# Last attention's way out, norm, gate and scatter merged into one stage; attention biases added to x by GpSimd

## The diff under test

Both attention stages get the bias of the output projection, load it spread over all partitions, and GpSimd adds it to x, one tile of 128 tokens for each of the 16 groups of heads. The bias matmul and the row of ones go from `residual_stage`, which now serves the first cross attention only. `route_stage` takes `attended` and Wo and does the last attention's way out, the norm, the gate, the choice and the scatter batch by batch. TensorE keeps the normalised and turned x in SBUF for the gate. The two best of eight are found by VectorE's max and max_index on the logits, and the share of the second comes from one exponential of the difference. A running count per expert (`taken`) replaces the scan over all tiles. The table of tiles is made after the last batch, as before.

```diff
-def attention_stage(nc, name, q_parts, k_parts, v_sb, attended, rep, ident, masks=None):
+def attention_stage(nc, name, q_parts, k_parts, v_sb, attended, rep, ident, masks=None, x=None, bias=None):
...
+            if bias is not None:
+                sp.dma_start(bias_sb[:], bias.partition_broadcast(P)).then_inc(bias_loaded, 16)
...
+                if bias is not None:
+                    if i == 0:
+                        pool.wait_ge(bias_loaded, 16)
+                    nc.gpsimd.tensor_tensor(x[:, i], x[:, i], bias_sb[:], op=ALU.add).then_inc(biased, 1)
...
+            if bias is not None:
+                pool.wait_ge(biased, TT)
...
-def residual_stage(nc, name, x, x_t, ident, attended, wo, bo):
+def residual_stage(nc, name, x, x_t, ident, attended, wo):
...
-                    nc.tensor.matmul(to, ones[:], bo_sb[:], start=True, stop=False)
                     for k in range(KC):
                         last = nc.tensor.matmul(to, att_t[:, b % 2, k, sc * P:(sc + 1) * P], wo_sb[:, k],
-                                                start=False, stop=(k == KC - 1))
+                                                start=(k == 0), stop=(k == KC - 1))
...
-def route_stage(nc, name, x, x_t, gate_w, order, counting, routed, y, table):
+def route_stage(nc, name, x, ident, attended, wo, gate_w, counting, routed, y, table):
...
+                sp.wait_ge(normed, (b + 1) * SC)
+                sp.dma_start(y[b * S:(b + 1) * S].rearrange("(c p) d -> p c d", p=P), rows[:, 0, chunks(b), 0:D])\
+                  .then_inc(y_stored, 16)
...
+            for b in range(B):
+                pool.wait_ge(normed, (b + 1) * SC)
+                pool.wait_ge(copied, b + 1)
+                pool.wait_ge(shares_done, 2 * b + 2)
+                pool.wait_ge(slots_done, b + 1)
+                for t in range(b * SC, (b + 1) * SC):
+                    for choice in range(2):
+                        nc.gpsimd.indirect_dma_start(
+                            routed, bass.IndirectOffsetOnAxis(ap=slot[:, t, choice:choice + 1].bitcast(U32), axis=0),
+                            rows[:, choice, t], None).then_inc(routed_done, 16)
             pool.wait_ge(routed_done, 16 * 2 * TT)
...
+            def way_out(b):
+                pe.wait_ge(att_kept, b + 1)
+                if b:
+                    pe.wait_ge(summed, b * SC)
+                for sc in range(SC):
+                    to = ps[:, OUT + sc // 2, sc % 2 * D:(sc % 2 + 1) * D]
+                    for k in range(KC):
+                        last = nc.tensor.matmul(to, att_t[:, b % 2, k, sc * P:(sc + 1) * P], wo_sb[:, k],
+                                                start=(k == 0), stop=(k == KC - 1))
+                    if sc % 2:
+                        last.then_inc(out_ready, 1)
...
+            def turn_normed(b):
+                if b:
+                    pe.wait_ge(x_kept, b)
+                for sc in range(SC):
+                    t = b * SC + sc
+                    pe.wait_ge(normed, t + 1)
+                    for k in range(KC):
+                        last = nc.tensor.transpose(ps[:, KEEP + k, sc * P:(sc + 1) * P], rows[:, 0, t, k * P:(k + 1) * P], ident[:])
+                last.then_inc(x_turned, 1)
+
+            def ask(b):
+                pe.wait_ge(x_kept, b + 1)
+                if b:
+                    pe.wait_ge(logits_kept, b)
+                for sc in range(SC):
+                    for k in range(KC):
+                        last = nc.tensor.matmul(ps[:, LOGITS, sc * E1:(sc + 1) * E1], x_t[:, b % 2, k, sc * P:(sc + 1) * P], w_sb[:, k],
+                                                start=(k == 0), stop=(k == KC - 1))
+                last.then_inc(logits_ready, 1)
+
+            def place(b):
+
+                pe.wait_ge(chosen_done, b + 1)
+                if b:
+                    pe.wait_ge(slots_done, b)
+                to = ps[:, PLACE, 0:SC * E1]
+                nc.tensor.matmul(to, earlier[:], chosen[:].rearrange("p c e -> p (c e)"), start=True, stop=False)
+                nc.tensor.matmul(to, ones[:], taken[:, chunks(b)].rearrange("p c e -> p (c e)"), start=False, stop=True)\
+                  .then_inc(placed, 1)
...
+            turn_attended(0)
+            pe.wait_ge(loaded, 16)
+            way_out(0)
+            turn_attended(1)
+            pe.wait_ge(gate_loaded, 32)
+            pe.wait_ge(numbered, 4)
+            for b in range(B):
+                if b + 1 < B:
+                    way_out(b + 1)
+                turn_normed(b)
+                ask(b)
+                if b + 2 < B:
+                    turn_attended(b + 2)
+                place(b)
+            pe.wait_ge(slots_done, B)
...
+            def normalise(b):
+                act.wait_ge(moments_done, (b + 1) * SC)
+                nc.scalar.activation(rstd[:, chunks(b)], moments[:, chunks(b), 1], ACT.Sqrt, bias=eps[:, 0:1]).then_inc(root_done, 1)
+                act.wait_ge(scaled, 2 * b + 2)
+                for sc in range(SC):
...
+            def keep_normed(b):
+                act.wait_ge(x_turned, b + 1)
+                if b >= 2:
+                    act.wait_ge(logits_ready, b - 1)
+                nc.scalar.activation(x_t[:, b % 2], ps[:, KEEP:KEEP + KC], ACT.Copy).then_inc(x_kept, 1)
+                act.wait_ge(normed, (b + 1) * SC)
+                nc.scalar.activation(rows[:, 1, chunks(b), 0:D], rows[:, 0, chunks(b), 0:D], ACT.Copy).then_inc(copied, 1)
+                act.wait_ge(logits_ready, b + 1)
+                nc.scalar.activation(logits[:, chunks(b)], ps[:, LOGITS, 0:SC * E1].rearrange("p (c e) -> p c e", e=E1), ACT.Copy)\
+                  .then_inc(logits_kept, 1)
+
+            def weigh(b):
+                act.wait_ge(apart, b + 1)
+                nc.scalar.activation(odds[:, chunks(b)], odds[:, chunks(b)], ACT.Exp).then_inc(odds_done, 1)
+
...
+            for b in range(B):
+                keep_normed(b)
+                if b + 2 < B:
+                    keep_attended(b + 2)
+                if b + 1 < B:
+                    normalise(b + 1)
+                weigh(b)
...
+            def choose(b):
+
+                dve.wait_ge(logits_kept, b + 1)
+                for t in range(b * SC, (b + 1) * SC):
+                    last = nc.vector.max(best[:, t], logits[:, t])
+                then_wait(last)
+                nc.vector.tensor_tensor(odds[:, chunks(b)], best[:, chunks(b), 1], best[:, chunks(b), 0], op=ALU.subtract)\
+                  .then_inc(apart, 1)
+                for t in range(b * SC, (b + 1) * SC):
+                    last = nc.vector.max_index(found[:, t], best[:, t], logits[:, t])
+                then_wait(last)
+                then_wait(nc.vector.tensor_copy(found_f[:, chunks(b)], found[:, chunks(b), 0:2]))
+                then_wait(nc.vector.tensor_tensor(picked[:], found_f[:, chunks(b)].unsqueeze(3).to_broadcast([P, SC, 2, E1]),
+                                                  numbers[:, 0:E1].unsqueeze(1).unsqueeze(1).to_broadcast([P, SC, 2, E1]),
+                                                  op=ALU.is_equal))
+                if b:
+                    dve.wait_ge(placed, b)
+                then_wait(nc.vector.tensor_tensor(chosen[:], picked[:, :, 0], picked[:, :, 1], op=ALU.add))
+                for sc in range(SC):
+                    t = b * SC + sc
+                    last = nc.vector.tensor_tensor(taken[:, t + 1], taken[:, t], chosen[:, sc], op=ALU.add)
+                    if sc + 1 < SC:
+                        then_wait(last)
+                last.then_inc(chosen_done, 1)
+                dve.wait_ge(odds_done, b + 1)
+                then_wait(nc.vector.tensor_scalar_add(total[:, chunks(b)], odds[:, chunks(b)], 1.0))
+                then_wait(nc.vector.reciprocal(total[:, chunks(b)], total[:, chunks(b)]))
+                dve.wait_ge(numbered, 4)
+                nc.vector.tensor_copy(rows[:, 0, chunks(b), D], total[:, chunks(b)]).then_inc(shares_done, 1)
+                nc.vector.tensor_tensor(rows[:, 1, chunks(b), D], odds[:, chunks(b)], total[:, chunks(b)], op=ALU.mult)\
+                  .then_inc(shares_done, 1)
+                dve.wait_ge(placed, b + 1)
+                dve.wait_ge(chosen_done, b + 1)
+                then_wait(nc.vector.tensor_tensor(
+                    picked[:], picked[:], ps[:, PLACE, 0:SC * E1].rearrange("p (c e) -> p c e", e=E1).unsqueeze(2)
+                    .to_broadcast([P, SC, 2, E1]), op=ALU.mult))
+                then_wait(nc.vector.tensor_reduce(slot_f[:, chunks(b)], picked[:], axis=AX.X, op=ALU.add))
+                nc.vector.tensor_copy(slot[:, chunks(b)], slot_f[:, chunks(b)]).then_inc(slots_done, 1)
...
+            for b in range(B):
+                if b + 1 < B:
+                    statistics(b + 1)
+                choose(b)
+
+            dve.wait_ge(placed, B + 1)
...
-                attention_stage(nc, "x0a", q_parts, x0_k, v0, attended, 1, ident)
```

(176 more changed lines are left out.)

## The computation

```python
# cross attention of a layer (out is the heads' output, 256 features a token)
x = _layernorm(x + (out @ Wo.T + bo))
# last layer: two of eight experts
router_logits = x @ gate_w.T
probs = softmax(router_logits)
topw, sel = top_k(probs, 2)
topw = topw / sum(topw)
# each chosen expert: down(up * gelu(gate)), weighted by topw and summed per token
x = _layernorm(x + experts(x, sel, topw))
```

## Where the time went without the edit

| what | value |
|---|---|
| median of 3 runs | 1964.8 us |
| the profiled execution's own time | 1968.03 us |
| its span | 1966.3 us |
| mean granted TensorE clock | 0.869 |
| busy share TensorE, VectorE, ScalarE, GpSimd | 77%, 63%, 48%, 14% |
| last work of the last residual stage ends | 1431.91 us |
| route stage, first issue to first issue of the mixture | 1435.13 to 1516.96 us |
| one load of ScalarE's table in either stage | 1.28 us |

### Profiler output for the unedited kernel

One profiled execution on the slowest core, in us unless ns is written; L12 is line 12 of the kernel. 1 busy time (PEld: TensorE's weight loads), 2 busy tenths in 40 slices (PEclk: granted clock), 3 DMA queues, 4 the chain that ended last, 5 costly groups with the idle time before them and its releaser, 6 DMA issues. The chain is left out here.

```text
span 1966.3 us, 27848 instructions
## 1 busy us (share of the span) xinstructions
PE 1505.1 (77%) x9562; PEld 975.7 (50%) x9562; DVE 1239.3 (63%) x2315; ACT 937.5 (48%) x1194; POOL 279.4 (14%) x293
## 2 busy tenths in 40 slices
PE   7957888547888864995566379999830899999993
PEld 4632333212333434995232123333530899999993
DVE  3657886537887126884667377774220677777774
ACT  2214777304777332663343126666320566666661
POOL 0010000010000002673000100000005112222121
PEclk9977999866999686998787669999755899999997
DMA  7561331152331054984300322220044777777753
GB/s 232 168 146 34 67 72 27 43 120 42 66 66 34 6 186 145 236 229 91 107 22 21 77 48 66 50 65 3 27 139 135 236 205 203 212 223 220 212 166 97
DMA packets 203163, 223.35 MB, mean 114 GB/s; under 512 B 30386, under 2 KB 163124, under 8 KB 203060
## 3 DMA queue, kind: packets, MB, share of 16 engines
q1 hardware_dynamic: 186692, 201.31, 35.9%
q0 software_dynamic: 14304, 18.65, 5.6%
q10 hardware_dynamic: 2064, 2.10, 0.3%
HBM read 169.11 MB, written 52.48 MB: 113 GB/s over the span
## 5 line engine op out<-in xcount | busy, mean ns | idle before, releaser
L2007 PE MATMUL mx_ps<-mx_x_hi,mx_up_hi 128*128 128x256 f32 x736 | 206.9, 281 | 12.1 <-DVE mx_x_lo L2106 12.1
L2007 PE MATMUL mx_ps<-mx_x_hi,mx_up_lo 128*128 128x256 f32 x736 | 206.7, 281 | 0.0
L2007 PE MATMUL mx_ps<-mx_x_lo,mx_up_hi 128*128 128x256 f32 x736 | 206.7, 281 | 0.0
L832 DVE CUSTOM_DVE_ANT_0 x1a_masked<-x1a_ps,mask_q 128x512 f32<-128x512 f32 x256 | 166.5, 688 | 59.7 <-PE x1a_ps L718 59.0
L835 DVE TENSOR_REDUCE l0a_shift<-l0a_ps 128x1 fp32r<-128x512 f32 x256 | 164.8, 685 | 35.6 <-PE l0a_ps L718 27.0
L835 DVE TENSOR_REDUCE x0a_shift<-x0a_ps 128x1 fp32r<-128x512 f32 x256 | 164.8, 685 | 35.4 <-PE x0a_ps L718 26.8
L805 ACT ACTIVATE x1a_probs<-x1a_ps 128x1024 f32<-128x1024 f32 x128 | 124.3, 1022 | 103.0 <-PE x1a_ps L736 102.9
L805 ACT ACTIVATE l0a_probs<-l0a_ps 128x1024 f32<-128x1024 f32 x128 | 123.9, 1022 | 82.8 <-PE l0a_ps L730 80.1
L805 ACT ACTIVATE x0a_probs<-x0a_ps 128x1024 f32<-128x1024 f32 x128 | 123.9, 1022 | 71.7 <-PE x0a_ps L730 69.0
L2007 PEld LDWEIGHTS mx_ps<-mx_x_hi,mx_up_hi 128*128 128x128 f32 x736 | 139.7, 190 | 12.5 <-issue 12.5
L2098 DVE TENSOR_TENSOR mx_up_lo<-mx_staged,mx_up_hi 128x1024 fp32r<-128x1024 f32 x92 | 112.1, 1219 | 50.6 <-ACT mx_up_hi L2049 49.7
(11 more groups left out here) (356 smaller groups left out, 3412.6 us busy)
## 6 DMA issues: line engine op xcount, KB each, us to landing
mx_staged<-in_L_ffn_gate_up_w SPq DMA_DIRECT2D x184, 256.0 KB, 4.3
mx_staged<-in_L_ffn_down_w SPq DMA_DIRECT2D x46, 512.0 KB, 5.7
ee_staged<-in_L_ffn_w SPq DMA_DIRECT2D x64, 256.0 KB, 4.0
ee_staged<-in_L_ffn_w SPq DMA_DIRECT2D x16, 512.0 KB, 5.1
mx_rows<-routed SPq DMA_DIRECT2D x23, 256.0 KB, 2.8
x_k<-pr_x_hi SPq DMA_DIRECT2D x16, 256.0 KB
x_k<-pr_x_lo SPq DMA_DIRECT2D x16, 256.0 KB
l0a_q<-q_parts SPq DMA_DIRECT2D x32, 128.0 KB, 3.5
```

The costliest lines, as they stand in the source:

```text
L832: nc.vector.tensor_tensor_reduce(masked[:, j], ps[:, bank], masks[0][:, sc], 1.0, LEAST, ALU.add, ALU.max, largest[:, m:m + 1]).then_inc(m ...
L2007: last = nc.tensor.matmul(ps[:, 2 * (pair % 2) + which, f * SLOTS:(f + 1) * SLOTS], w[:, par, pair, k, which, cols], x[:, par, k], start=( ...
```

## Measured

Change in run time: -3.1%.

The changed kernel takes 1905.7 us, the median of 4 runs (1901.05 to 1910.81), against 1965.1 us: a ratio of 0.9693 (95% interval 0.9662 to 0.9724), 59 us less where 35 were forecast. The profiled executions went from a span of 1966.3 us to 1902.3.

| stretch | before, us | after, us | difference |
|---|---|---|---|
| program start to first residual stage | 654.4 | 650.0 | -4.4 |
| first residual stage: first transposition to the next stage's first load | 60.3 | 37.8 | -22.5 |
| that load to the last attention's first matmul | 412.5 | 412.8 | +0.3 |
| last attention, to its last reciprocal | 251.2 | 261.3 | +10.1 |
| that reciprocal to the mixture's first load | 138.7 | 93.2 | -45.5 |

What follows compares the result with a forecast made beforehand. Nothing overlaps in the 138.7 us from the last attention's end to the mixture; TensorE bounds the first residual stage's first half. Savings of 26 + 10 - 1 made 35 us less: 1930 us, range 1908 to 1946.

Steps and rivals of the forecast that it cites:

- merged stage: Last attention's end to the mixture's first load: four batches of 24 us, 113 us against 135 with scatter and tail; 26 saved.
- GpSimd's additions: Attention stages, where GpSimd is nearly idle: its 32 additions of the bias to x, with 1 us of cost allowed.
- The bias matmuls: First residual stage: their removal saves 1.22 us a chunk at low clock, 0.69 at high, 16 chunks; 10 us taken.
- The ring: Merged stage: TensorE waits for each choice, clock stays low; 33 us a batch, 148 us, kernel about 1973; slower: 0.04.
- ScalarE loaded its table: Merged stage, choosing done per batch: Sqrt and Exp swap ScalarE's table eight times at 1.28 us, as added latency.
- Eight scatters behind the last choice: End of the merged stage: only eight scatters, 10 us, remain after the last choice instead of 40 us.
- a tail of 6: After the last scatter, before the mixture's first load: 6 us, as in the profile before the change.

## Afterwards

### Why the prediction was too cautious

The direction and the place were right: 35 us less were forecast and 59 measured, so the time of 1905.7 us fell below the range of 1908 to 1946. The main cause of the measured gain is that the bias no longer passes TensorE as matmuls of a single row: with the merged stage kept and these matmuls put back into both stages the kernel took 1949.0 us, so 43 of the 59 us hang on them, with what GpSimd's additions cost instead already paid. They lengthen every chunk (the projection of 128 tokens) and hold the granted clock at 1.2 GHz for longer. The forecast priced them at their listed durations and took the clock nearly as it stood in the trace before.

- **The bias matmuls cost more than their own time.** The forecast took them at 1.22 us a chunk, low clock, and 0.69, high clock, and booked 10 us for their removal from the first residual stage; it lost 22.5. At an equal clock a chunk with a single-row pair takes 3.15 us (1.2 GHz) or 1.69 (2.4 GHz), and one without about 1.65 or 0.91 (a quarter of 6.59 and of 3.62), so the removal is worth 1.5 or 0.78 us a chunk. Before, eight chunks ran at each clock, so I estimate at most 18 us from this and at least 4 from the clock. With single-row matmuls in the stream, TensorE was granted 1.2 GHz for the first 34 us of that stage before the change, and for 18 us with them put back into the changed kernel; without them it has 2.4 GHz after 8 us. As 128-row matmuls with the same instructions and columns they left the kernel at 1910.1 us instead of 1949.0: 39 us hang on the rows alone. Not all of the 39 is clock: a chunk with one row takes 0.40 us longer than one with 128 rows at 2.4 GHz and 0.43 to 0.59 longer at 1.2, so I estimate for the 32 chunks of both stages (12 at the high clock, 20 at the low) at most 13 to 17 us, which leaves 22 or more to the clock. Why the rows move the clock is not shown.
- **The merged stage was sized too long.** This is the step that failed most: four batches of 24 us each, so the last slots (the places to scatter to, known once the experts are chosen) at 97 us and 113 us for the stage, with 4 us allowed for faster batches, so 26 us saved. It saved 45.5, at 93.2 us from the last reciprocal to the mixture's first load against 138.7 before. The slots came at 26, 44, 60 and 70 us after the start. The four projections took 5.48, 3.69, 6.59 and 6.13 us, 22 together where 33 were forecast. Some 7 of these 11 us are the chunk: its 2.08 us were read beside single-row matmuls, and without them even a projection almost wholly at 1.2 GHz takes 6.59 us and not 8.3. Some 4 are the clock; both are my estimates from these four times. The other 16 us by which the slots came early lie in the steps between, which the forecast did not list one by one; the last batch, which has no projection in front of it, took 10 us. What the clock does to this stage shows with bias matmuls in it: with single rows it took 128.9 us, with 128 rows 99.7. No run holds the clock low without single-row matmuls, so its share in the forecast's error stays an estimate.
- **The halves apart.** Merging alone, with the single-row bias, takes the kernel only to 1949.0 us, about 15 less (8 to 21); the bias by GpSimd alone to 1934.6, 31 less (21 to 41); both together save 59. Whether the halves help each other, these intervals leave open.
- **The ring was real but cheaper.** It was the forecast's strongest way to a slower kernel: TensorE waits for each choice, and the gaps keep the clock low. TensorE waits 4.2 to 5.7 us for a choice, and the granted clock does fall there: the next projection takes 6.59 us instead of 3.62. It rises again towards the end of the projection; after the third wait, with no projection left, it stays low. ScalarE loaded its table six times in the stage, not eight.
- **Eight scatters behind the last choice, 10 us, and a tail of 6.** Right in kind. The last scatter starts 10.0 us after the last slots; the mixture's first load comes 9.1 us after the last scatter's end, so the tail was 3 us short. From 1426.0 us on GpSimd's last 16 scatters follow each other 1.27 us apart with no wait for slots, so an earlier last choice alone would have gained almost nothing.
- **GpSimd's additions were not nearly free.** 1 us was allowed; the last attention is 10 us longer than before, and some 7 us longer than in the two merged kernels without additions. With the additions VectorE's small negation meets GpSimd and takes 637 ns (median) instead of 175, 4.8 us in all; what makes up the rest is not shown. The Trainium skill, "SBUF — State Buffer", Who interferes with whom, says that such a tensor-by-scalar operation of VectorE, in a mode that uses two ports, can contend with GpSimd for a shared port pair, and that the later one blocks until the first is done; the trace agrees (0.73 us of addition, the negation starting 0.12 us into it and over with it), though no run shows the mode. The first attention has no negation of its own (its maximum comes out negated), and its time did not grow: 214.0 us against 216.9.
- **Rest.** The profiles also differ by 6 us in stretches that the sum did not count. The attention stages without an edit vary by up to 4 us between traces, so I put no cause to it.

### What to carry to other kernels

Look at the granted clock beside a stage's busy share: where TensorE shows no gap and still has 1.2 GHz, look at its instructions. Here it was the bias given as a single-row matmul; the same matmul over 128 rows took 39 us off the kernel, and its removal shortened the two stages of the changed kernel from 53.2 and 128.9 us to 37.8 and 93.2. A duration read from a row beside another kind of matmul need not hold without it (2.08 us a chunk against 1.65), and a forecast for a stage whose instruction mix changes should be made at both clock levels. Work moved to an idle GpSimd can still hold up VectorE, so see which VectorE instruction will start just after it.

### What the runs showed of the hardware that was not expected

With one single-row matmul pair to every two 128-row pairs, TensorE was granted 0.50 of the clock for 18 us in one trace of the first residual stage and 34 in another, in stretches that show it 8.00 us busy in 8.00, and for nearly all of 106 us in the merged stage, waits included. With 128 rows in their place it had 1.00 after 8 to 9 us in both stages, in the merged one until its first wait for a choice. At an equal clock the chunk with the single-row pair took 1.69 us against 1.29 (2.4 GHz), and 3.15 against 2.56 to 2.72 (1.2 GHz).
